# Output-projection weights of a transformer block: two buffers of two chunks for three of one

### What is the reference?

```python
qf = h @ Wq.T; kf = h @ Wk.T                  # h = layernorm(x), rank 64
scores = einsum('hr,bir,bjr->bhij', ones((16, 64)), qf, kf)
attn = softmax(scores)
v = (h @ Wv.T).reshape(b, s, 16, 128).transpose(0, 2, 1, 3)
out = einsum('bhij,bhjd->bhid', attn, v)
x = x + out.transpose(0, 2, 1, 3).reshape(b, s, 2048) @ Wo.T
h = layernorm(x)
g = silu(einsum('bsd,hd->bsh', h, W1)) * einsum('bsd,hd->bsh', h, W3)
x = x + einsum('bsh,dh->bsd', fwht(g), W2)    # 8192 hidden units
```

### What does the change do?

`wo_sb` becomes two buffers of 128 x 2048 in place of three of 128 x 1024. A load fetches two chunks (2*dp and 2*dp + 1) in one DMA; the sixteen matmuls that read it signal once, behind the last. Buffers take 8,192 bytes a partition instead of 6,144, up to the end of the arena.

```diff
--- before.py
+++ after.py
@@ -198,7 +198,7 @@
         y1_r = [carve(ar2, i * 16384, BF16, [128, 16, TT]) for i in range(2)]
         oa_sb = carve(ar2, 0, BF16, [128, 16, TT])
         vt_sb = [carve(ar2, 16384 + i * 2048, BF16, [128, 1024]) for i in range(4)]
-        wo_sb = [carve(ar2, 24576 + i * 2048, BF16, [128, 1024]) for i in range(3)]
+        wo_sb = [carve(ar2, 24576 + i * 4096, BF16, [128, 2048]) for i in range(2)]
         w1_sb = [carve(ar2, i * 8192, BF16, [128, 16, 256]) for i in range(2)]
         w3_sb = [carve(ar2, 16384 + i * 8192, BF16, [128, 16, 256]) for i in range(2)]
 
@@ -411,7 +411,7 @@
             ev_kf_all = _maxev(state["ev_kf"], state["a_ac"], state["a_dv"])
             ev_bank_free = [None] * 8
             ev_vt_free = [None, None, None, None]
-            ev_wo_free = [None, None, None]
+            ev_wo_free = [None, None]
             ev_xr_free = [None, None]
             ev_pt_free = None
             for hf in range(2):
@@ -535,23 +535,25 @@
                 woT_src = woT.rearrange("(c p) o -> p c o", c=16, p=128)
                 ev_womm = None
                 for oB in range(2):
-                    for dc2 in range(16):
-                        k = (oB * 16 + dc2) % 3
+                    for dp in range(8):
+                        k = (oB * 8 + dp) % 2
                         ev_wol = P.dma("gpsimd", f"wo{k}", wo_sb[k][:, :],
-                                       woT_src[:, dc2, oB * 1024:(oB + 1) * 1024],
+                                       woT_src[:, 2 * dp:2 * dp + 2, oB * 1024:(oB + 1) * 1024],
                                        waits=_maxev(ev_wo_free[k],
-                                                    state["a_pe"] if (hf == 0 and oB == 0 and dc2 < 3) else None))
-                        for oc in range(8):
-                            ev_womm = P.emit("tensor",
-                                   lambda e, oc=oc, k=k, dc2=dc2: e.matmul(
-                                       bank[oc][:, :],
-                                       wo_sb[k][:, oc * 128:(oc + 1) * 128],
-                                       oa_sb[:, dc2, :],
-                                       start=(dc2 == 0), stop=(dc2 == 15)),
-                                   waits=_maxev(ev_wol if oc == 0 else None,
-                                                ev_oa_ev[dc2] if oc == 0 else None,
-                                                ev_bank_free[oc] if dc2 == 0 else None),
-                                   inc=("pe" if oc == 7 else None))
+                                                    state["a_pe"] if (hf == 0 and oB == 0 and dp < 2) else None))
+                        for j2 in range(2):
+                            dc2 = 2 * dp + j2
+                            for oc in range(8):
+                                ev_womm = P.emit("tensor",
+                                       lambda e, oc=oc, k=k, j2=j2, dc2=dc2: e.matmul(
+                                           bank[oc][:, :],
+                                           wo_sb[k][:, j2 * 1024 + oc * 128:j2 * 1024 + (oc + 1) * 128],
+                                           oa_sb[:, dc2, :],
+                                           start=(dc2 == 0), stop=(dc2 == 15)),
+                                       waits=_maxev(ev_wol if (j2 == 0 and oc == 0) else None,
+                                                    ev_oa_ev[dc2] if oc == 0 else None,
+                                                    ev_bank_free[oc] if dc2 == 0 else None),
+                                       inc=("pe" if (j2 == 1 and oc == 7) else None))
                         ev_wo_free[k] = ev_womm
                     for op2 in range(4):
                         oo = oB * 8 + 2 * op2
```

### Where does the old version spend its time?

How to read it: one execution, slowest core, us unless ns; L and a number is a source line. 1 busy time by engine, 2 the same in 40 slices (tenths; PEclk the granted TensorE clock), 3 DMA queues, 4 the chain that set the end, 5 groups by cost and what they waited for, 6 DMA issues and landing times.

```text
span 2909.9 us, 27511 instructions; the slowest of 8 cores (2878.9 to 2909.9 us)
## 1 busy us (share of the span) xinstructions
PE 2504.1 (86%) x10676; PEld 1038.1 (36%) x10676; DVE 429.2 (15%) x384; ACT 441.1 (15%) x662; POOL 149.5 (5%) x282
## 2 busy tenths in 40 slices
PE   2789999997996589765999999999999559898988
PEld 0333333342332124222444444444444104343433
DVE  1322222223010340113011000000001000000000
ACT  1222222212000120010111111111111350000000
POOL 1000000000001000110000000000000001111111
PEclk9999999996998689987999999999999659999999
DMA  9422222011346214652535344443533688898988
GB/s 147 84 55 56 56 57 56 30 35 33 119 122 111 53 59 137 115 91 38 112 79 105 82 101 89 93 98 84 105 79 77 205 275 214 209 223 212 220 211 204
DMA packets 143406, 329.58 MB, mean 113 GB/s; under 512 B 14720, under 2 KB 31104, under 8 KB 133552
## 3 DMA queue, kind: packets, MB, share of 16 engines
q0 software_dynamic: 40752, 143.25, 28.4%
q1 hardware_dynamic: 63360, 125.84, 14.5%
q10 hardware_dynamic: 39168, 58.74, 5.8%
HBM read 412.19 MB, written 58.72 MB: 162 GB/s over the span
## 4 chain that ended last, share of the span: by engine, by line
PE 71%; DMA 15%; DVE 5%; ACT 5%; issue 2%; ACTq 0%; POOL 0%; DVEq 0%; POOLq 0%; SPq 0%
PE pp L724 15%; PE pp L738 15%; PE pp L362 13%; PE pp L836 13%; PE pp L514 8%; DMA arena<-woT 3%; DMA v_scratch<-v_sb 3%; DMA h_scratch<-h2s 2%; PE pp L546 2%; ACT xsq L268 2%; DMA arena<-w2H 2%; DVE mx_parts L432 2%; DMA h64p_t<-h64p 1%; DMA outT<-arena 1%; ACT h2s L802 1%
## 5 line engine op out<-in xcount | busy, mean ns | idle before, releaser
L836 PE MATMUL pp<-arena 128*128 128x512 bf16 x2048 | 458.5, 386 | 48.3 <-DVE arena L855 25.2
L362 PE MATMUL pp<-arena 128*128 128x512 bf16 x2048 | 444.6, 379 | 0.0
L724 PE MATMUL pp<-arena 128*128 128x512 bf16 x1024 | 390.1, 384 | 13.0 <-DVE arena L657 13.0
L724 PE MATMUL pp<-y2h,arena 128*128 128x512 bf16 x1024 | 389.2, 383 | 13.3 <-DMA arena<-w1H 13.3
L738 PE MATMUL pp<-y2h,arena 128*128 128x512 bf16 x1024 | 387.3, 381 | 2.1 <-DMA arena<-w3H 2.1
L738 PE MATMUL pp<-arena 128*128 128x512 bf16 x1024 | 385.6, 379 | 0.0
L836 PEld LDWEIGHTS pp<-arena 128*128 128x128 bf16 x2048 | 200.5, 99 | 306.7 <-issue 80.3
L362 PEld LDWEIGHTS pp<-arena 128*128 128x128 bf16 x2048 | 199.3, 98 | 245.4 <-issue 7.1
L514 PE MATMUL pp<-arena 128*128 128x512 bf16 x1024 | 233.4, 389 | 8.2 <-DVE arena L528 7.1
L755 DVE TENSOR_TENSOR sg<-sg,pp 128x512 bf16<-128x512 bf16 x128 | 88.1, 688 | 844.5 <-PE pp L738 837.9
L546 PE MATMUL pp<-arena 128*128 128x512 bf16 x512 | 137.3, 418 | 67.1 <-DMA arena<-woT 45.0
(11 more groups left out here) (86 smaller groups left out, 1118.8 us busy)
## 6 DMA issues: line engine op xcount, KB each, us to landing
arena<-h_scratch SPq DMA_DIRECT2D x160, 512.0 KB, 5.1
arena<-w1H POOLq DMA_DIRECT2D x32, 1024.0 KB, 8.1
arena<-w3H POOLq DMA_DIRECT2D x32, 1024.0 KB, 12.8
arena<-w2H POOLq DMA_DIRECT2D x128, 256.0 KB, 5.7
arena<-xH POOLq DMA_DIRECT2D x8, 2048.0 KB, 16.2
v_scratch<-v_sb ACTq DMA_DIRECT2D x128, 128.0 KB, 1.8
arena<-woT POOLq DMA_DIRECT2D x64, 256.0 KB, 5.2
arena<-v_scratch SPq DMA_DIRECT2D x64, 256.0 KB, 2.9
```

Of the source, the lines that this page charges most:

```text
L362: lambda e, pv=pv, c=c, ts=ts, ob=ob, y1=y1: e.matmul(bank[pv][:, :], y1[:, c, ts * 128:(ts + 1) * 128], wv_r[:, c, ob * TT:(ob + 1) * TT] ...
L724: lambda e, c=c, k=k, j=j, tt=tt: e.matmul(bank[tt][:, :], w1_sb[k][:, c, j * 128:(j + 1) * 128], y2rhs(c, tt), start=(c == 0), stop=(c == ...
L836: lambda e, bk=bk, oc=oc, tt=tt, k=k, bj=bj, bp=bp: e.matmul(bank[bk][:, :], w2_sb[k][:, bj * 512 + oc * 128: bj * 512 + (oc + 1) * 128], ...
```

### How fast was the old version?

| | |
|---|---|
| time before, median | 2910.97 us |
| profiled execution's own time | 2911.49 us |
| its span, slowest core (core 6) | 2909.9 us |
| spans of the eight cores | 2878.9 to 2909.9 us |
| mean granted TensorE clock of core 6 | 0.918 |
| TensorE matmuls, share of the span | 2504.1 us, 86% |
| output projection, 512 matmuls of line 546 | 137.3 us |
| scores and softmax times V, 1024 matmuls of line 514 | 233.4 us |

### What was predicted before the run?

It took TensorE's 45.0 us of weight waits, 1.5% of 2910.97 us, as the ceiling of gain. Four passes, each 2.5 us less to 0.5 us more, likeliest 5 us less in all, gave 2906 us, range 2892 to 2923 us.

### What happened to the run time?

Run time stayed within half a per cent, up by 0.36%.

The changed kernel took 1.0036 times the time of the kernel before, 95% interval 1.0023 to 1.0049: some 10 us more, worked out as 0.0036 of 2911 us. The median over all 32 runs was 2927.97 us (the kernel before: 2913.12 us over 31); some runs in it had the cores of a die slowed down for reasons outside the kernel, the ratio leaves those out, and the other runs of the changed kernel lie between 2911.68 and 2938.11 us. The profiled execution took 2923.2 us.

A forecast was written before the change was run, and what follows sets the result against it.

The forecast's parts named there:

- one transfer of double size, 3.8 us of matmuls and 0.5 us: Output projection loop: forecast cycle of one two-chunk buffer, serving four chunks; 0.5 us is until GpSimd issues again.
- the 10.6 to 11.6 forecast: Output projection loop after the change: forecast buffer cycle in us, 2.65 to 2.9 us a chunk, no real gain.
- The landing of the double transfer: Weight loads of the output projection: two-chunk transfer forecast at 6.2 to 7.2 us, single chunk 5.2 us.
- The gain of up to 10 us, likeliest 5 us: Four output projection passes together: 10 us less to 2 us more, from 2.5 less to 0.5 more each.
- The lengths of the passes: Output projection, each of four passes: 41.9 us forecast before the change, 39.4 to 42.4 us afterwards.
- The way to the other side: Projection loop: two double transfers share engines, land after 9 us; cycle 13.3, pass 47.5, time 2933 us.
- The ceiling of 1.5%: Output projection, four passes: 45.0 us of TensorE waits for wo transfers caps prefetch gain; over 2% faster given 0.02.

### Why was the prediction wrong?

The main cause of the measured outcome, 0.36% slower, is TensorE's clock. Two buffers of two chunks turn many waits of about 1 us into one of 3 to 4 us a cycle, and behind such waits TensorE often runs at half clock, 1.2 GHz. Slow matmuls (started 0.30 to 0.52 us after the one before them, against 0.216 us at full clock) rose from 47 to 99 a core in the output projection, worth 10.3 us, while all else in the projection got 1.7 us shorter. Shown by the run that kept TensorE busy with matmuls on zeros through the long waits of the changed kernel: with 144 matmuls more the projection fell from 200.8 to 187.7 us, slow matmuls to 39, and the time to 0.9998 of the kernel before. The slow clock in the bursts behind the long waits, 12.3 us a core, was gone.

Point by point:

- The step that failed: a cycle was priced as "one transfer of double size, 3.8 us of matmuls and 0.5 us". The 3.8 us took the matmuls' pace for a constant. Over all cores the burst behind the long wait carried 1.0 us of slow clock; the mean cycle was 11.6 us, the upper end of the 10.6 to 11.6 forecast, and 10.6 us with the clock held up. On core 4, the worst, the sixteen matmuls took 6.33 us behind a wait of 3.9 us and the cycle 13.7 us; with the clock held up it was 9.9 us. (The terms forecast add up to 10.5 to 11.5 us, a slip of 0.1 us.) The hint was there before the change: in a stretch of the second pass, 915 to 970 us, the granted clock of core 6 was 0.81, and 0.96 in the loop of the first pass. The clock did not enter the sum.
- The landing of the double transfer, forecast at 6.2 to 7.2 us, was 5.9 us as a mean over the cores. This term was a little pessimistic and cannot explain a loss.
- The gain of up to 10 us, likeliest 5 us, inside the four passes was of the right kind: without the excess of slow matmuls they were 4.2 us shorter together. Between the two passes of a half, which the forecast left out, 2.5 us were lost, so 1.7 us remain. The lengths of the passes were too small, 41.9 us forecast for the kernel before and 46.9 us measured: in both kernels the first two chunks take over 10 us, while their matmuls wait for VectorE. That cancels in the difference.
- The way to the other side was put down to double transfers that land after 9 us, for a cycle of 13.3 us. Such cycles came up, most of all on core 4 (13.7 us), but there the transfer took 6.7 us and slow matmuls made up the difference. That the price of these cycles was near was luck; the mechanism was another.
- The ceiling of 1.5%, the 45.0 us of waits for weights, was right for moves within 2%; four buffers of one chunk won 1.05% with the changed kernel's memory. The forecast didn't ask what that fourth chunk was worth undivided. It was worth 29.5 us of projection; releasing the four in pairs, behind sixteen matmuls, gave back 22.9 us, and loading in pairs, which is the changed kernel, 15.2 us more.
- The forecast started from core 6, the slowest before, which already had 64 slow matmuls and the longest wait of the eight (45.0 us; core 4 had 34.6). The change was felt most on core 4: 144 slow matmuls, and it became the slowest. The link with the whole span is loose, though: core 2 had 114 and the shortest span.

Left open: the mean span rose by 13.4 us and the projection by 8.6. The other 4.8 us lie in stages that the change doesn't touch, with spreads among the cores of 3 to 5 us, and no run tells whether they are more than chance.

The Trainium skill, page "TensorE: Matmul & The Clock Gate", section "HAM oscillation — how this bites in real kernels", describes the same course: a wait for the next slice of an operand throttles the array, and each tile then starts at half rate. This trace agrees in kind and not in every case: of the 85 waits of 3 to 5 us inside the passes of the changed kernel, on eight cores, 55 had four or more slow matmuls among the sixteen weight loads behind it. The page "DMA: Bandwidth & Descriptors" of the Trainium skill, section "Bandwidth", advises large transfers because small ones use the engines badly. The trace agrees on the transfer itself (256 KB in 5.0 us, 512 KB in 5.9 us), and the kernel was slower all the same.

### What carries over to other kernels?

Where a loop waits for transfers that rotate through a few buffers, what counted here is how many pieces are independently on their way and how early each is released, not the bytes per transfer: the same memory gave -1.05% in four pieces and +0.36% in two. When waits are merged into fewer and longer ones, look at the granted clock and at the mean time of one matmul beside the sum of idle time, for the sum may hardly move while the work behind each wait slows down (here TensorE's idle time in the projection went from 63.0 to 65.3 us a core, and its slow clock from 9.6 to 19.9 us). A spare slot is worth adding undivided before transfers are made larger.

### What did the runs show of the hardware?

- Matmuls on a tile of zeros keep TensorE's clock up as far as these runs show: with twelve of them in each long wait slow matmuls fell from 99 to 39 a core, while 144 matmuls were added.
- Slow matmuls follow the longer waits. In the changed kernel 55 of the 85 waits of 3 to 5 us inside the passes had four or more slow matmuls behind them, and of 18 bursts behind a wait of 2 to 3 us one had. Between the two passes of a half TensorE waits longest, 5.4 to 9.0 us in the kernel before. Two matmuls follow there, then mostly a pause of about 1.4 us, and then slow ones: 4 to 11 among the next twenty weight loads, in all 16 cases on the eight cores, and no fewer than 4 in any of the six kernels. With those at the start of the other passes, 27 to 32 slow matmuls a core stand in the first two chunks of the passes in every kernel, most of the 39 that remain where long waits inside the passes are filled or gone.
- Doubling a transfer from 256 to 512 KB added 0.9 us to its landing. Having four instead of three single transfers in rotation added 0.5 us (5.0 to 5.5 us).
